# Global heads scored between the last projections, V as weights, and the second norm in PSUM, in an eight-core transformer block

## Chip, cores, metric

One Trainium2 chip, all 8 cores, no traffic between them: each core computes 256 of the 2048 rows of the output. The time is device microseconds of the slowest core; the engines are TensorE (PE), VectorE (DVE), ScalarE (ACT), GpSimd (POOL) and SyncE (SP, which here only issues transfers). All data are float32; products are made in three passes of float32r parts (high×high, high×low, low×high).

## The reference

```python
mod = (silu(c) @ wmod)                     # six rows of 512: sa, ca, ga, sb, cb, gb
ga, gb = sign * max(|.|, 0.25)
h = layernorm(x) * (1 + ca) + sa           # x: 2048 x 512
q, k, v = h Wq^T, h Wk^T, h Wv^T           # 32 heads of 64; rope on q and k
# heads 0..29: blocks of 256 queries see themselves and 128 keys before, causal
# heads 30, 31 (global): causal over all 2048 keys
x = x + ga * (softmax(q k^T / 8) v Wo^T + bo)
h = layernorm(x) * (1 + cb) + sb
g = silu(h w_gate) * (h w_up)              # 512 -> 2048
g = the two largest of each four in |g| kept, the others zero
x = x + gb * (g w_down)
```

## The kernel before

A core owns two tiles of 128 rows (queries) and numbers the 16 tiles of the sequence as slots, its own the last two. Each engine has its own program, written out by hand; semaphores join them, and every order below is that of the source.

**Units.** Most of the work is a list `SIDE` of units, each a product or transposition into one of three PSUM banks in turn (`bank(u)`), so a unit waits until the unit three before it is read (`side_read`). ("T", k, c) turns a chunk of the normed rows of group k; ("G", k, j) projects k and v of the global heads for two slots, ("KT", k) turns those keys; ("Q"/"K"/"V", o, t) projects eight heads for a tile; ("TK"/"TQ", p) turns keys or queries of pair p; ("O", o, t) is the output projection of octet o; ("AG",) turns the result of the global heads; ("MR", i) spreads a gate. PE computes a unit, ACT writes its float32r high half, DVE the low half or rope's products, POOL rope's sum. `BEFORE` lists those ahead of the global stage.

**Weights** come in 1 MB units by `STREAM`: SP loads one (`load`, L114) when the one two before it in the ring is split, ACT writes high halves (`high`, L125), POOL low halves (`low`, L137), two instructions each. `GLOBAL_SPLITS` puts those of K1, Q1 and V1 between the global steps; `PAIR_SPLITS` puts two into each pair of local heads.

**Global stage.** Four rows (head × own tile), r = 0..3, of four chunks of 512 keys. Per chunk: scores (`g_scores_chunk`, L853, 64 rows of the array), mask and row maximum (`g_row_max`, L1163), exponential with sum (`g_exponents`, L625), four transposes (`g_turn`, L863), high half (`g_weights_high`, L633), low half (`g_weights_low`, L1172), values (`g_values`, L876: turned probabilities are the weights, V moves, 128 columns). Scores of row r+1 stand between the turns of row r; `ps_s` and `ps_p` have two banks each, so turn n waits for the low half of n-2. `g_output` (L1185, L1187) divides and adds V's two halves into `ag_tok`.

**Pairs.** 15 pairs of local heads follow, each with two or three projection units; PE is full there. ("AG",) stands in the last pair.

**End of attention.** O(3, t) is built in parts. `residual(t)` multiplies by the gate and adds into `x1`; the statistics of tile 0 are followed by `last_sums(1)`, `last_low(1)`, then square root (ACT L758, behind `last_high(1)`), reciprocal, scaling (L1336), transposes (PE L1008), four scalings by the modulation (L1342) and splits into `ffn_hi`, `ffn_lo` (`v_tok` in the profile). Tile 1's residual is also here. Then a block ends: all engines meet.

**FFN.** `stage_ffn` norms tile 1 (statistics, root L1445, scaling L1589, `turn_second` L1482, L1593, high L1452, low L1596) while PE computes gate and up of tile 0 (L1501). ACT's order is root, split of u1, silu, high half. DVE then multiplies (`members`, L1545) and selects two of four (`select`, L1557 to L1570). POOL splits beside it (`SHARED`: one half by POOL, one by DVE, L144).

Of the kernel before, what the change touches and what calls it, by code (L numbers as in the profile page):

```python
# [31 lines left out]
D = 64  # L32
# [29 lines left out]
def f32(ap):  # L62
    return ap.bitcast(F32)
# [7 lines left out]
class Weights:  # L71
# [75 lines left out]
    def wait_split(self, pe, u):  # L147
        pe.wait_ge(self.lo_done, self.low_count(u))
        if u in SHARED:
# [13 lines left out]
NORM_AFTER = {("T", k, 3): k + 1 for k in range(GROUPS - 1)}  # L163
G_ROWS = 4
G_STEPS = G_ROWS * 4

GLOBAL_SIDE = {-1: [("V", 0, 2)], G_STEPS - 2: [("TK", 0)], G_STEPS - 1: [("TQ", 0)]}
# [35 lines left out]
SIDE = (BEFORE + [u for s in range(-1, G_STEPS) for u in GLOBAL_SIDE.get(s, [])]  # L203
# [3 lines left out]
HIGHED = [u for u in SIDE if u[0] in ("T", "G", "V", "KT", "QT", "AG", "TK", "TQ")]  # L207
# [43 lines left out]
PAIR_SPLITS, _queue = {}, []  # L251
# [5 lines left out]
GLOBAL_SPLITS = {4 * (_i // 2 + 1) + _i % 2: [(_u, _i % 2)] for _i, _u in enumerate(_u for _u in ("K1", "Q1", "V1") for _ in range(2))}  # L257
SPLIT_BEFORE = {("T", 2, 3): ["V0"]}
# [10 lines left out]
def stage_attention(nc, hold, wmod, x_groups, c_rep, rope, masks, bo_rep, w, modc, ident, own):  # L269


    with ExitStack() as keep:
# [22 lines left out]
        g_den = sb("g_den", [P, 2, 4], F32, hold)  # L295
        ag_tok = sb("ag_tok", [P, OWN, P], F32, hold)
# [5 lines left out]
        with ExitStack() as first:  # L302
# [14 lines left out]
            with ExitStack() as rows:  # L317
                prob_g = sb("prob_g", [P, 2, TOK], F32, rows)
                ptg_hi = sb("ptg_hi", [P, PT_RING, GT * P], F32R, rows)
                ptg_lo = sb("ptg_lo", [P, PT_RING, GT * P], F32R, rows)  # L320

# [26 lines left out]
        banks = [keep.enter_context(nc.psum_tensor(f"side{i}", [P, 512], F32)) for i in range(3)]  # L348
# [11 lines left out]
        g_scores, g_max, g_min, g_exp, g_sum, g_rden = sem("g_scores"), sem("g_max"), sem("g_min"), sem("g_exp"), sem("g_sum"), sem("g_rden")  # L360
        g_pt, g_pt_hi, g_pt_lo, g_pv, g_half, g_out = sem("g_pt"), sem("g_pt_hi"), sem("g_pt_lo"), sem("g_pv"), sem("g_half"), sem("g_out")
# [3 lines left out]
        mod_loaded, mod_done = [sem(f"mod_loaded{i}") for i in range(2)], sem("mod_done")  # L365
# [13 lines left out]
        def g_bank(r):  # L379

            return ps_o if r % 2 else bank(("TQ", 0))

        def g_row(r):
            return divmod(r, 2)
# [1326 lines left out]
```

## Time and profile before

| | |
|---|---|
| median of 3 runs | 393.56 us (393.21 to 415.35) |
| the profiled execution | 391.57 us |
| its span, core 1 (slowest of 386.1 to 389.7) | 389.7 us |
| granted PE clock, mean of that core | 0.966 |
| global stage, first scores to last values | 94.2 to 134.3 us |
| first matmul of the FFN | 303.33 us |

The profile shows one execution on the slowest core. Times in rows are us from the span's start unless marked ns. PE's records overlap, since matmuls are pipelined: their starts tell more than their sums. A row's bracket gives the idle time of its engine before it and what ended it.

### The profile page before, as it was taken

What the parts mean: (1) busy time and instruction counts of PE and PEld (TensorE: products, weight loads), DVE (VectorE), ACT (ScalarE), POOL (GpSimd) and SP (SyncE); (2) the same over time, 40 slices, a digit from 0 to 9 for tenths busy, and PEclk for the clock granted to TensorE, in tenths of its full rate; (3) what the DMA queues carried; (4) which work ended last, traced back from release to release, by engine and by line L of the source; (5) the groups of instructions that cost most, each with busy time, mean ns of one, the idle gap of its engine ahead of it and who ended that gap; (6) DMA issues with size and microseconds to landing.
All of it is one profiled execution on the core that took longest, in us unless ns stands there. A gap on an engine that the chain in (4) does not pass through costs nothing. (4 is left out here: it accounts for less than half of the span.)

```text
span 389.4 us, 5983 instructions; the slowest of 8 cores (386.1 to 389.7 us)
## 1 busy us (share of the span) xinstructions
PE 337.3 (87%) x1943; PEld 279.8 (72%) x1943; DVE 286.3 (74%) x743; ACT 231.1 (59%) x466; POOL 157.8 (41%) x95
## 2 busy tenths in 40 slices
PE   0439869699999999999999999999893897989896
PEld 0339757678688868888888888888681685778684
DVE  1863764654576588889988899888875499798974
ACT  3465665632678757786777778888662536363310
POOL 0037171711036423745273727556674224253200
PEclk9999988999999999999999999999996688899999
DMA  7999261110003291442008215433314570502001
GB/s 172 302 319 303 61 205 64 49 61 0 1 2 108 37 328 72 131 167 82 2 7 291 87 29 151 169 109 110 109 50 167 187 246 0 215 17 93 0 3 54
DMA packets 12127, 44.36 MB, mean 114 GB/s; under 512 B 1088, under 2 KB 4160, under 8 KB 8640
## 3 DMA queue, kind: packets, MB, share of 16 engines
q1 hardware_dynamic: 10944, 39.78, 31.1%
q10 hardware_dynamic: 1152, 4.19, 3.7%
q8 instruction: 16, 0.26, 0.3%
q14 instruction: 15, 0.12, 0.1%
HBM read 43.45 MB, written 0.52 MB: 113 GB/s over the span
## 5 line engine op out<-in xcount | busy, mean ns | idle before, releaser
L137 POOL TENSOR_TENSOR w_lo<-w_raw,w_hi 128x1024 fp32r<-128x1024 f32 (+1 forms) x39 | 88.4, 2284 | 84.7 <-ACT w_hi L125 67.8
L770 PE MATMUL side<-w_hi,hT_hi 128*128 128x512 f32 (+3 forms) x152 | 41.8, 400 | 11.8 <-DVE hT_lo L1122 7.2
L694 ACT ACTIVATE prob<-prob,negmax 128x256 f32<-128x256 f32 (+1 forms) x60 | 33.4, 561 | 15.7 <-DVE negmax L1219 15.7
L125 ACT ACTIVATE w_hi<-w_raw 128x1024 fp32r<-128x1024 f32 (+1 forms) x40 | 38.8, 1008 | 5.2 <-DMA w_raw<-wq 5.2
L770 PE MATMUL side<-w_lo,hT_hi 128*128 128x512 f32 (+3 forms) x152 | 38.6, 378 | 0.0
L770 PE MATMUL side<-w_hi,hT_lo 128*128 128x512 f32 (+3 forms) x152 | 38.6, 378 | 0.0
L770 PEld LDWEIGHTS side<-w_hi,hT_hi 128*128 128x128 f32 x152 | 26.4, 203 | 16.2 <-DVE hT_lo L1122 7.5
L1219 DVE CUSTOM_DVE_ANT_0 prob<-ps_s,mask_sb 128x256 f32<-128x256 f32 (+1 forms) x60 | 26.9, 486 | 12.1 <-PE ps_s L912 12.0
L653 ACT ACTIVATE pt_hi<-ps_p 128x512 fp32r<-128x512 f32 (+2 forms) x44 | 21.4, 523 | 18.0 <-PE ps_p L932 18.0
L770 PEld LDWEIGHTS side<-w_hi,hT_lo 128*128 128x128 f32 x152 | 28.4, 200 | 4.7
L770 PEld LDWEIGHTS side<-w_lo,hT_hi 128*128 128x128 f32 x152 | 28.4, 200 | 4.6
L479 POOL TENSOR_TENSOR k_tok<-rope_parts 128x512 f32<-128x512 f32 (+1 forms) x12 | 14.7, 1221 | 38.3 <-DVE rope_parts L1044 38.3
L788 PE MATMUL side<-ident,xg 128*128 128x128 f32 x64 | 11.4, 317 | 18.7 <-ACT xg L547 13.8
L137 POOL TENSOR_TENSOR w_lo<-w_late_raw,w_hi 128x1024 fp32r<-128x1024 f32 x6 | 15.3, 2556 | 25.6 <-ACT w_hi L125 25.6
L1224 DVE TENSOR_TENSOR pt_lo<-ps_p,pt_hi 128x512 fp32r<-128x512 f32 (+2 forms) x44 | 24.9, 593 | 0.4 <-ACT pt_hi L653 0.4
L1041 DVE TENSOR_TENSOR rope_parts<-side,rope_sb 128x512 f32<-128x512 f32 (+2 forms) x29 | 16.8, 578 | 10.0 <-PE side L770 7.5
L788 PEld LDWEIGHTS side<-ident,xg 128*128 128x128 f32 x64 | 8.5, 161 | 20.5 <-issue 13.8
L932 PE MATMUL ps_p<-ident,prob 128*128 128x128 f32 x150 | 21.3, 272 | 0.7 <-DVE prob L1238 0.7
L963 PE MATMUL ps_o<-pt_hi,v_tok 128*128 128x256 f32 (+1 forms) x84 | 20.5, 284 | 1.3 <-DVE pt_lo L1224 1.3
L963 PE MATMUL ps_o<-pt_lo,v_tok 128*128 128x256 f32 (+1 forms) x84 | 20.0, 279 | 0.0
L932 PEld LDWEIGHTS ps_p<-ident,prob 128*128 128x128 f32 x150 | 17.6, 140 | 2.7 <-issue 1.1
L1501 PE MATMUL ps_u<-w_hi,v_tok 128*128 128x512 f32 x64 | 18.5, 419 | 0.0
(211 smaller groups left out, 905.7 us busy)
## 6 DMA issues: line engine op xcount, KB each, us to landing
xg<-x_groups SPq DMA_DIRECT2D x16, 256.0 KB, 8.1
w_raw<-wo SPq DMA_DIRECT2D x4, 1024.0 KB, 5.2
w_raw<-wq SPq DMA_DIRECT2D x3, 1024.0 KB, 11.4
w_raw<-wk SPq DMA_DIRECT2D x3, 1024.0 KB, 9.7
w_raw<-wv SPq DMA_DIRECT2D x3, 1024.0 KB, 4.9
w_late_raw<-wd SPq DMA_DIRECT2D x3, 1024.0 KB, 7.4
w_mod<-wmod SPq DMA_DIRECT2D x4, 512.0 KB, 9.7
rope_sb<-wmod ACTq DMA_DIRECT2D x4, 512.0 KB, 6.2
```

The source lines that it names most:

```text
L125: self.nc.scalar.activation(self.parts(u)[0][:, part, 0:n], raw[:, part, 0:n], ACT.Copy).then_inc(self.hi_done, 1)
L137: self.nc.gpsimd.tensor_tensor(self.parts(u)[1][:, part, 0:n], self.raw_place(u)[0][:, part, 0:n], f32(self.parts(u)[0][:, part, 0:n]), AL ...
L653: nc.scalar.activation(hi, src, ACT.Copy).then_inc(pt_high, 1)
L694: nc.scalar.activation(row, row, ACT.Exp, bias=negmax[:, c:c + 1], scale=-1.0, accum_out=den[:, c:c + 1]).then_inc(exped, 1)
L770: last = nc.tensor.matmul(out, left[a][:, c, left_cols], right[b][:, c, right_cols], start=(k == 0), stop=(k == 3 * n_chunks - 1))
L788: last = nc.tensor.transpose(out[:, i * P:(i + 1) * P], xg_tile(k, i)[:, c * P:(c + 1) * P], ident[:, :])
L932: last = nc.tensor.transpose(out[:, b * P:(b + 1) * P], prob[:, hd, block * P:(block + 1) * P], ident[:, :])
L963: last = nc.tensor.matmul(ps_o[:, out + q0:out + OWN * P], v_tok[o % 2][:, t, 2 * (j % 4) + hd, :], pt[:, p0:p0 + OWN * P - q0], start=(n ...
L1041: nc.vector.tensor_tensor(t1, src, cos, ALU.mult)
L1219: nc.vector.tensor_tensor_reduce(row, src, mask[:, m0:m1], NEG_SCALE, 3e38, ALU.add, ALU.min, negmax[:, c:c + 1]).then_inc(row_max, 1)
L1224: nc.vector.tensor_tensor(lo, src, f32(hi), ALU.subtract).then_inc(pt_low, 1)
L1501: last = nc.tensor.matmul(out_bank[t][:, :], a[:, c, cols], b[:, c, :], start=(k == 0), stop=(k == 3 * HC - 1))
```

## The change

- **Lead.** The last units of `BEFORE` and eight score steps ("S", tile, chunk) form `G_LEAD`. A step scores one chunk for both heads, the two heads' passes alternating on rows 0 to 63 and 64 to 127 of the array. All 16 row maxima come before the turns, in four buffers (`prob_g10` is an added 8 KB), and there is one minimum per tile and head pair.
- **Exponentials.** Eight for tile 0 of both heads, in a row; then those of tile 1 between the turns.
- **Turns.** 16 turns, each of two slots × two tiles of one head, over four banks; turn n waits for the low half of n-4. Values: V's halves are the weights, up to 256 columns move, both heads into `ps_o`, one above the other half.
- **Result.** ACT copies `ps_o`, DVE adds the halves, and the reciprocals of the sums are spread, turned by PE ("AG" at turn 14) and multiplied. The high half of it stays at its place in the last pair, the low half goes to POOL.
- **Splits.** K1 behind T(3,3), Q1 behind G(3,1), V1 in pair 0.
- **Norm of tile 0.** The residual stays in PSUM (`ps_p[1]`), statistics and scaling read it there, `last_sums(1)` and `last_low(1)` come after the scaling; the root's table is loaded by a root of `eps` ahead of `last_copied(1)`; ACT copies the residual to `x1` later.
- **Tile 1** is gated, added and normed in the FFN's block, in the bank of O(3,1), which becomes `ps_d[0]`. `turn_second` stands after four matmuls of u0. POOL does g1's second half there, and waits for the second tile's low half before u1's. d0's load moves into the block's SP program, ahead of the late ones.

```diff
-          ("T", 3, 0), ..., ("T", 3, 2), ("T", 3, 3), ("V", 0, 0), ("G", 3, 0), ("G", 3, 1), ("V", 0, 1), ("KT", 3)]
+          ("T", 3, 0), ..., ("T", 3, 2), ("T", 3, 3)]
+G_LEAD = [("V", 0, 0), ("S", 0, 3), ("G", 3, 0), ("S", 0, 0), ("G", 3, 1), ("S", 0, 1), ("V", 0, 1), ("S", 1, 3), ("KT", 3),
+          ("S", 1, 0), ("S", 1, 1), ("S", 0, 2), ("S", 1, 2), ("V", 0, 2)]
-GLOBAL_SIDE = {-1: [("V", 0, 2)], G_STEPS - 2: [("TK", 0)], G_STEPS - 1: [("TQ", 0)]}
+G_TURNS = 16
+G_SIDE = {9: [("TK", 0)], 11: [("TQ", 0)], 14: [("AG",)]}
-PAIR_SPLITS, _queue = {}, []
+PAIR_SPLITS, _queue = {}, [("V1", _h, ("V", 0, 2)) for _h in range(2)]
-SPLIT_BEFORE = {("T", 2, 3): ["V0"]}
+SPLIT_BEFORE = {("T", 2, 3): ["V0"], ("T", 3, 3): ["K1"], ("G", 3, 1): ["Q1"]}
...
+                def g_scores_step(qt, ch):
+                    if i >= 2:
+                        pe.wait_ge(g_max, 2 * (i - 1))
+                    for m, (a, b) in enumerate(((qg_hi, kg_hi), (qg_hi, kg_lo), (qg_lo, kg_hi))):
+                        for hd in range(2):
+                            rows = slice(D * hd, D * hd + D)
+                            last = nc.tensor.matmul(g_score_bank(i, hd)[:, 0:width], a[rows, ...], b[rows, ...], ...)
+                def g_turn(n):
+                    pe.wait_ge(g_exp, G_EXPS.index((hd, 1, n % 8 // 2)) + 1)
+                    if n >= 4:
+                        pe.wait_ge(g_pt_lo, n - 3)
+                    for b, (t, qt) in enumerate(g_blocks(n)):
+                        last = nc.tensor.transpose(g_turn_bank(n)[:, b * P:(b + 1) * P], prob_g[hd][qt][...], ident[:, :])
+                def g_values(n):
+                        for m, pt in enumerate((ptg_hi, ptg_lo)):
+                            last = nc.tensor.matmul(ps_o[:, out + queries[0] * P:out + OWN * P], vg[:, t, hd, :],
+                                                    pt[:, n % PT_RING, p0:p0 + len(queries) * P], ...)
...
+                    if u == ("S", 0, 2):
+                        for hd, qt, ch in G_EXPS[0:8]:
+                            g_exponent(hd, qt, ch)
+                for ch in range(2):
+                    g_exponent(0, 1, ch)
+                for n in range(G_TURNS):
+                    g_weights_high(n)
+                    if n % 2 == 1 and n // 2 + 2 < 8:
+                        hd, ch = divmod(n // 2 + 2, 4)
+                        g_exponent(hd, 1, ch)
+                nc.scalar.activation(both[:, :, :], ps_o[...], ACT.Copy).then_inc(g_copied, 1)
...
+                nc.scalar.activation(std[:, 1:2], eps[:, 0:1], ACT.Sqrt)
+                act.wait_ge(n_step, 2)
+                nc.scalar.activation(std[:, 0:1], mv[:, 0, 1:2], ACT.Sqrt, bias=eps[:, 0:1]).then_inc(n_std, 1)
                 last_copied(1)
                 last_high(1)
-                nc.scalar.activation(std[:, 0:1], mv[:, 0, 1:2], ACT.Sqrt, bias=eps[:, 0:1]).then_inc(n_std, 1)
+                nc.scalar.activation(x1[:, 0, :], ps_p[1][:, :], ACT.Copy)
...
-                nc.vector.bn_stats(stats[:, 0, :], x1[:, 0, :])
+                nc.vector.bn_stats(stats[:, 0, :], ps_p[1][:, :])
-                last_sums(1)
-                last_low(1)
-                nc.vector.tensor_scalar(yacc[:, 0, :], x1[:, 0, :], mv[:, 0, 0:1], rstd[:, 0:1], ...)
-                residual(1)
+                nc.vector.tensor_scalar(yacc[:, 0, :], ps_p[1][:, :], mv[:, 0, 0:1], rstd[:, 0:1], ...)
+                last_sums(1)
+                last_low(1)
...
+                w.load(sp, "d0")
                 for u in LOADED_LATE:
                     w.load(sp, u)
+                w.low(pool, "g1", (1,))
+                pool.wait_ge(n_low, 1)
                 for u in SHARED:
                     w.low(pool, u, (0,))
+                act.wait_ge(n_step, 3)
+                nc.scalar.activation(x1[:, 1, :], ps_d[0][:, :], ACT.Copy).then_inc(x_copied, 1)
                 split(-1)
+                dve.wait_ge(last_sum_done, 1)
+                nc.vector.tensor_tensor(ps_d[0][:, :], ps_d[0][:, :], gates[:, 0, :], ALU.mult)
+                nc.vector.tensor_tensor(ps_d[0][:, :], ps_d[0][:, :], x1[:, 1, :], ALU.add)
+                nc.vector.bn_stats(stats[:, :], ps_d[0][:, :]).then_inc(n_step, 1)
```

## Rows read from the trace of the kernel before

**Rows 1.** The page: busy us of each engine, share of the span, instructions.

```profile
PE 335.7 (86%) x1943; PEld 278.5 (71%) x1943; DVE 286.2 (73%) x743; ACT 231.2 (59%) x466; POOL 157.9 (41%) x95
```

**Rows 2.** Stretches: from:to, length, busy us by engine, granted PE clock, DMA share, GB/s.

```profile
94.20:134.70 40.50, 38.51 (x262) 32.40 (x261) 26.47 (x72) 29.05 (x60) 14.26 (x6) 1.00 0.10 29
85.50:94.20 8.70, 8.70 (x61) 7.85 (x60) 2.99 (x9) 1.37 (x3) 1.47 (x2) 1.00 0.01 2
...
294.00:296.00 2.00, 0.00 (x0) 0.00 (x0) 0.82 (x2) 1.10 (x2) 2.00 (x2) 0.65 0.00 0
...
308.00:310.00 2.00, 2.00 (x11) 1.63 (x11) 0.92 (x3) 0.60 (x1) 0.00 (x0) 0.93 1.04 291
```

**Rows 3.** Waits from 94.2 to 134.7 us: waiter <- releaser, us, times, longest.

```profile
DVE ptg_lo L1172 <- ACT ptg_hi L633: 7.8, 10, 1.5
```

**Rows 4.** Groups by line, same stretch: shapes, count, busy us, mean ns, idle before.

```profile
L625 ACT ACTIVATE prob_g<-prob_g,negmax 128x512 f32<-128x512 f32 (+1 forms) x16 | 11.2, 702 | 0.4 <-DVE negmax L1167 0.4
...
L1163 DVE CUSTOM_DVE_ANT_0 prob_g<-ps_s,mask_sb 128x512 f32<-128x512 f32 (+1 forms) x16 | 10.2, 669 | 3.8 <-PE ps_s L853 3.8
...
L633 ACT ACTIVATE ptg_hi<-ps_p 128x512 fp32r<-128x512 f32 (+1 forms) x16 | 9.3, 578 | 4.9 <-PE ps_p L863 4.9
...
L125 ACT ACTIVATE w_hi<-w_raw 128x1024 fp32r<-128x1024 f32 x6 | 6.3, 1053 | 0.0
```

**Rows 5.** Timeline, global stage and pair 0: start, us, engine, line, operation [idle before].

```profile
101.62 0.73 ACT L625 ACTIVATE prob_g<-prob_g,negmax 128x512 f32<-128x512 f32 x1 [0.40 <-DVE negmax L1167]
...
102.55 0.42 PEld L863 LDWEIGHTS ps_p<-ident,prob_g 128*128 128x128 f32 x4 [0.36 <-ACT prob_g L625]
...
104.36 0.58 ACT L633 ACTIVATE ptg_hi<-ps_p 128x512 fp32r<-128x512 f32 x1
...
104.72 0.42 PEld L863 LDWEIGHTS ps_p<-ident,prob_g 128*128 128x128 f32 x4 [0.36 <-ACT prob_g L625]
...
104.96 0.69 DVE L1172 TENSOR_TENSOR ptg_lo<-ps_p,ptg_hi 128x512 fp32r<-128x512 f32 x1 [1.55 <-ACT ptg_hi L633]
105.42 0.60 ACT L633 ACTIVATE ptg_hi<-ps_p 128x512 fp32r<-128x512 f32 x1 [0.49 <-PE ps_p L863]
...
134.44 0.28 PE L912 MATMUL ps_s<-k_lo,q_hi 64*128 64x256 f32 x2
...
134.91 0.41 DVE L1219 CUSTOM_DVE_ANT_0 prob<-ps_s,mask_sb 128x256 f32<-128x256 f32 x1
```

**Rows 6.** Timeline, end of attention and the FFN's first matmuls.

```profile
290.94 0.69 DVE L1328 BATCH_NORM_STATS2 stats<-x 128x6 f32<-128x512 f32 x1
...
293.52 1.28 ACT L758 ACT_TABLE_LOAD   x1
...
295.35 1.57 DVE L1336 TENSOR_SCALAR yacc<-x,mv,rstd 128x512 f32<-128x512 f32 x1
...
296.97 1.12 PE L1008 MATMUL ps_p<-ident,yacc 128*128 128x128 f32 x4 [4.10 <-DVE yacc L1336]
...
303.33 2.04 PE L1501 MATMUL ps_g<-hT_hi,v_tok 128*128 128x512 f32 x4 [3.97 <-PEq L416]
```

**Rows 7.** Timeline, start of the FFN.

```profile
304.48 1.99 ACT L125 ACTIVATE w_hi<-w_raw 128x1024 fp32r<-128x1024 f32 x2
...
304.81 0.55 DVE L1589 TENSOR_SCALAR yacc<-x,f_mv,f_rstd 128x512 f32<-128x512 f32 x1
...
305.60 2.37 POOL L137 TENSOR_TENSOR w_lo<-w_raw,w_hi 128x1024 fp32r<-128x1024 f32 x1 [8.97 <-ACT w_hi L125]
...
311.15 0.69 DVE L1596 TENSOR_TENSOR v_tok<-f_h,v_tok 128x512 fp32r<-128x512 f32 x1 [0.70 <-ACT v_tok L1452]
...
312.89 0.68 DVE L1545 TENSOR_TENSOR f_h<-ps_u,f_silu 128x512 f32<-128x512 f32 x1
```

**Rows 8.** The chain that ended last, one row of it: start, us, what.

```profile
316.84 2.33 DVE f_rank L1566
```

**Rows 9.** DMA issues: queue, count, KB each, median us from issue to landing.

```profile
rope_sb<-wmod ACTq DMA_DIRECT2D x4, 512.0 KB, 6.1
```

More of the change, by code:

```diff
@@ L346, in stage_attention @@
         ffn_hi, ffn_lo = [ffn_parts[:, i * HC * OWN * P:(i + 1) * HC * OWN * P].rearrange("p (c n) -> p c n", c=HC) for i in range(2)]
-        banks = [keep.enter_context(nc.psum_tensor(f"side{i}", [P, 512], F32)) for i in range(3)]
+        banks = [(hold if i == NUMBER[AFTER[-1]] % 3 else keep).enter_context(nc.psum_tensor(f"side{i}", [P, 512], F32)) for i in range(3)]
+        last_sums = banks[NUMBER[AFTER[-1]] % len(banks)]
         ps_s = [keep.enter_context(nc.psum_tensor(f"ps_s{i}", [P, 512], F32)) for i in range(2)]
@@ L503, in _ @@
                         w.low(pool, "K0")
-                for s in range(-1, G_STEPS):
-                    for u in GLOBAL_SIDE.get(s, []):
+                for u in G_LEAD:
+                    if u[0] != "S":
                         side(u)
-                    for name, h in GLOBAL_SPLITS.get(s, []):
-                        w.low(pool, name, (h,))
                 for j in range(LAST):
@@ L526, in _ @@
                     w.low(pool, name, (h,))
-                (name, h, _), (other, last_h, _) = PAIR_SPLITS[PAIRS]
-                w.low(pool, name, (h,))
                 gated_residual(1)
-                w.low(pool, other, (last_h,))
-                for u in AFTER:
-                    side(u)
+                w.low(pool, "g1", (0,))
             @block.scalar
@@ L880, in _ @@
[L880 to L897 removed]
+                    last.then_inc(last_sum_done if u == AFTER[-1] else side_done, 1)
@@ L898, in _ @@
+                for u in BEFORE:
+                    side(u)
+                for u in G_LEAD:
+                    if u[0] == "S":
+                        g_scores_step(u[1], u[2])
+                    else:
+                        side(u)
+                for n in range(G_TURNS):
+                    g_turn(n)
+                    if n >= 2:
+                        g_values(n - 2)
+                    for u in G_SIDE.get(n, []):
                         side(u)
-                g_values(G_ROWS - 1, 2)
@@ L990, in _ @@
                 pair_scores(LAST, 1)
-                side(("AG",))
                 values(LAST - 1)
@@ new lines, in g_sums @@
+                def g_sums():
+                    dve.wait_ge(g_copied, 1)
+                    for hd in range(2):
+                        rows, others = slice(hd * D, hd * D + D), slice(D - hd * D, 2 * D - hd * D)
+                        nc.vector.tensor_tensor(ag[rows, :], ps_o[rows, hd * OWN * P:(hd + 1) * OWN * P], both[others, hd, :], ALU.add).then_inc(g_out, 1)
+                dve.wait_ge(mask_loaded, 16)
+                for u in G_LEAD:
+                    if u[0] == "S":
+                        g_row_max(u[1], u[2])
+                    else:
+                        side(u)
@@ L1211, in pair_max @@
+                for n in range(G_TURNS):
+                    g_weights_low(n)
+                    if n == 12:
+                        g_inverses()
+                    for u in G_SIDE.get(n, []):
+                        if u == ("AG",):
+                            continue
+                        side(u)
+                g_sums()
+                side(("AG",))
                 def pair_max(j, qt, hd):
@@ L1311, in _ @@
                 weights_low(LAST - 1, 2)
-                side(("AG",))
                 inverses(LAST, 1)
@@ L1483, in turn_second, with gate_up @@
                     last.then_inc(n_turned, 1)
-                def gate_up(n, kind, tiles=range(OWN)):
+                TURN_SECOND_AT = 4
+                def gate_up(n, kind, tiles=range(OWN), between=None):
                     name = f"{kind}{n}"
```

296 lines of the change are left out of this document (125 added, 171 removed), and 4 rows, old and new, of tables (BEFORE, PAIR_UNITS).

## Prediction, made before the changed kernel was run

> **What bounds the kernel now.** I read the page's busy shares first: TensorE (PE) has work in 86% of the span and VectorE (DVE) in 73% [rows 1]. That is an average over unlike stages, so the stages come next. The change touches three: the two global heads (94.2 to 134.7 us), the end of attention (290 to 303 us) and the start of the FFN.
>
> The global stage is bound by a relay, not by an engine. In 40.5 us DVE is busy 26.5, ScalarE (ACT) 29.1, and PE shows 38.5 that its pipelined records overstate [rows 2]. The waits say who waits: DVE stands 7.8 us for the high halves of the turned weights from ACT [rows 3]. ACT's queue there holds 16 exponentials of 0.70, 16 high halves of 0.58 and six weight splits of 1.05, and the splits (6.3 us) have nothing to do with the global heads [rows 4]. One turn is a chain over three engines: turn on PE, 0.70 from its first weight load to ACT's start; high half; 0.6 later the low half on DVE, 0.69 long; then values on PE [rows 5]. Before, two PSUM banks hold turns in flight and scores of the next row come between.
>
> The end of attention is a chain too. In 294 to 296 us PE did nothing and its granted clock fell; the mean of 294 to 296 is 0.65, and at 308 to 310 it is still 0.93 [rows 2]. The reader sees why: the statistics of tile 0 are at 290.94, then ACT loads a table only at 293.52, the scaling on DVE takes 1.57 and ends at 296.92, and PE's transposes start at 296.97 [rows 6]. The second tile's projection, residual and norm follow, and the FFN starts at 303.33 at half clock (1.2 of 2.4 GHz: four matmuls of 512 columns span 2.04 us).
>
> **The change, part by part.**
>
> *Lead (scores between projection units).* PE: two heads' passes lie side by side, two 256-column matmuls in 0.28 us [rows 5], so eight steps of some 0.70 take 5.5 us where 16 took 11. This frees PE, which wasn't the limit, and by itself gains nothing. DVE: the 16 row maxima of 0.67 stay [rows 4], but 14 instead of 4 now stand ahead of the first exponential. Ten more are 6.7 us; from 85.5 to 94.2 DVE was busy only 3.0 of 8.7 us [rows 2], and it idled in most of what followed. Laying the units end to end (each row maximum behind its scores, V(0,0)'s high half behind the two splits of K1, some 2 us on ACT) I get the first exponential at 103.4 us instead of 101.62 [rows 5]. Bounds: 101.6 (all hidden) and 105. The splits of K1 and Q1 (four on ACT, four on GpSimd, POOL) move there, where ACT was busy 1.4 of 8.7 us: hidden; without that cover 4.2 us. V1's two go to pair 0, whose ACT has room; V1's load issues earlier, and the load of Q2 waits in SP's queue for V1's low half, V2's behind it; Q2 isn't needed before pair 2, so I cost this at 0, with 2 us as the other end.
>
> *Exponentials, then turns.* Eight exponentials (5.6 us) and V(0,2)'s copy (0.6) put the ninth at 109.6, and PE starts 0.93 after that (101.62 to 102.55 [rows 5]): 110.55. The unit V(0,2) ends on PE at about 105.6. So PE idles some 5 us in a place where it never did.
>
> *Sixteen turns.* ACT per two turns: two high halves and one exponential at back-to-back spacing, 0.5+0.5+0.7, so at least 0.85 a turn. The relay with four banks: 0.70, 0.6, 0.75, values 0.44, over three turns, also some 0.85. Placing the first ten turns by these spacings gives a period of 1.9 per two, 0.95 a turn (range 0.85 to 1.15). High half 0 at 111.25, plus 15×0.95, plus 0.5 for the copies of the first pair's K and Q: high half 15 at 126.0. Then 1.3 for its low half, 0.6 for the last values, 0.65 for the copy to SBUF, 0.88 for the two half-wide sums, 0.42 for the multiplication by the turned inverses: the first row maximum of pair 0 at 129.7 instead of 134.91 [rows 5]. That is 5.2 us earlier. Values with V as weights cost PE the same columns; the three tiny operations for the inverses (0.8) lie in DVE's slack of 0.3 a turn.
>
> *Cold start of the turns.* After an idle of 4 us (292.9 to 297.0) PE's four transposes span 1.12 us at half clock [rows 6]. With the idle of 5 us a turn needs 0.85 instead of 0.42 and its values the same. In the FFN the full clock came back about 5 us after work began at 303.33 (0.93 as mean of 308 to 310 [rows 2, 6]). Placing turns so for 5 us delays the chain by 1.0 us (0 to 2.5).
>
> *Pair 0.* PE has K1's first unit ready earlier than DVE wants it: +0.6. But the modulation rows are loaded by ACT's queue, now behind the copy, and land 6.1 us later [rows 9]: -0.4. AG's operations leave the last pair: up to 0.6, taken as 0. The pairs between are full on PE and only shift. Global part: 5.2-1.0+0.2 = **4.4 us** (1 to 7).
>
> *End of attention.* The square-root table is loaded before it is needed. Statistics end at 291.84 as before, then 0.3 on ACT, 0.16, and the scaling, now out of PSUM, which I take at 0.69, DVE's time for 512 columns out of PSUM as in the low half of [rows 5] (0.55 [rows 7] to 1.57 are the ends): done at 293.1 instead of 296.92. This also pushes the sums and low half of tile 1 to 294.4 (from 293.83); the last product follows to 295.2, the four scalings to 295.8, ACT and DVE to 296.7, the next block 0.3 later: FFN at 297.0, **6.3 us** earlier. PE never stops for 4 us, so the FFN may start at full clock. POOL gives up half a split of g1, else it would end at 296.7 too.
>
> *Start of the FFN.* Here part goes back. Gate product, residual, statistics (3×0.73), aggregate, root, reciprocal, scaling now stand inside the block: y is ready 3.6 us after its start, where it was 2.0. PE has tile 0's gate and four matmuls to do meanwhile. But ACT then has the copy of x (0.6), u1's split (2.0 [rows 7]), the silu table (1.28, as in [rows 6]) and silu before it can take the high half of the second tile: 305.0, ended 305.6; low half on DVE by 306.4. Before, the same low half ended at 311.84 and the products followed at 312.89 [rows 7]: 5.4 earlier. What is late next is ACT's queue, not PE, which stands 3 us. Further, u1's low half on POOL, done at 305.60 to 307.97 before [rows 7] while DVE idled, now waits for that low half and runs beside the selection.
>
> One rank step of DVE that normally lasts a fraction of a microsecond took 2.33 beside a POOL split [rows 8]. I charge 1.0 us (0 to 2.3). The Trainium skill ("SBUF — State Buffer", SBUF: two separate sides) says that GpSimd and DVE share a port pair that one instruction holds to its end, the other fully blocked. By that rule alone, with POOL first, the charge would be the upper end, 2.3; the row agrees in kind.
>
> d0's load goes from 296.7 to behind g1's last low half (about 299.4), ahead of the late loads in SP's queue; it is wanted at about 310, so it is hidden, and the late ones are delayed 3 us against a slack of over 8. FFN part: 5.4-1.0 = **4.4 us** (2.5 to 6).
>
> **Sum.** 4.4+4.4 = 8.8. The profiled span is 389.7, the profiled execution 391.57: 382.8. The median of the runs, 393.56, is 2.0 above it: **384.8 us**, 2.2% less. For the likeliest case alone, 382.5 to 388.
>
> **Rivals.**
> 1. *The global stage gives nothing* (all exponentials of the first rows behind all scores cost what the relay wins): for it, PE's idle of 5 us and a first turn 8 us later than before; against it, 27 us for 16 turns before and 15 by my spacing. Then 393.6-4.4 = 389.2. Chance 0.17.
> 2. *The FFN swallows the earlier norm*: ACT's queue and POOL's splits collide with the selection, DVE's long chain. Then only the global part, 389.2, or 388 if a little is left. Chance 0.13.
> 3. *Everything stays hidden*: no cold clock, POOL out of the way, 0.85 a turn. 1.0+1.5+1.0 more: 381.3. Chance 0.12.
> 4. *Slower: PE stays at half clock through the turns.* Then turn and values take 1.73 us, 16 of them 27.7 against 15.2, so 12.5 are lost: 393.6+12.5-5.2-4.4 = 396.5. It decides once the half clock lasts more than 12 turns (9.6 us won, 0.78 lost in each). Against it: at 303.33 PE worked its way out in 5 us. The Trainium skill ("TensorE: Matmul & The Clock Gate", HAM oscillation) describes such a clock falling again at each pause; by it the loss would recur at every gap. Chance 0.05.
> Left for my forecast: 0.53.
>
> **From cases to numbers.** The range 380.8 to 389.6 holds the forecast, rival 3 and most of 1 and 2. Two per cent, about what a measurement of this kernel can tell from no change, is 385.7. Forecast and rival 3 fall below it with 0.7 and nearly 1: 0.49 faster. Slower by 2% needs rival 4 beyond 401: 0.03, with 0.02 for what I haven't seen. The rest, 0.46, is within 2%.
>
> **What would show it.** First exponential at 103 to 104, first turn near 110.5 with a low granted clock, high halves 0.95 apart, pair 0's first row maximum near 130; a transposing PE near 293.2; the FFN's first matmul earlier than 303.33 by both parts, near 292.6; products of the FFN 9 to 10 us ahead of 312.9, and the selection with a POOL split inside. Wrong would be: turns over 1.3 apart, a scaling of 1.5 out of PSUM, an idle DVE before the first product of the FFN beyond 4 us, or pairs longer than before by late loads.

## The result, and the profile after

The changed kernel takes 387.96 us, median of four executions (387.64 to 389.09). Its ratio to the kernel before on the same chip is 0.9875, 95% interval 0.9848 to 0.9903: about 4.9 us less, within 2%. The forecast was 384.8 us, 8.8 less; the measured time lies inside its range. Measured twice more, on two chips, the ratio was 0.9867 and 0.9851, so the gain is real: 4.9 to 5.9 us. Executions in which one or more cores stand some 15 to 20 us longer at a lower clock, two of the first four of before and none of after, are left out of every ratio.

The page of the changed kernel (slowest core: core 6) answers to [rows 1]; the second line is the granted clock in 40 slices:

```profile
PE 330.9 (86%) x1883; PEld 274.0 (71%) x1883; DVE 287.3 (75%) x730; ACT 232.4 (60%) x470; POOL 160.1 (42%) x96
PEclk9959998999889999999999999999899898888887
```

PE's busy share is what it was, so the shares tell nothing again. The last eight digits of the clock do: most are 8, down to the end. Before, they were 9 at the end, and the 8s stood a little earlier:

```profile
PEclk9999988999999999999999999999996688899999
```

**The global stage.** Timeline of core 6, the rows that answer to [rows 5]: a DVE stop, the first exponential, the first turn, pair 0's first row maximum.

```profile
97.65 0.69 DVE L1142 TENSOR_TENSOR v_tok<-side,v_tok 128x512 fp32r<-128x512 f32 x1 [2.12 <-ACT v_tok L614]
104.44 0.72 ACT L636 ACTIVATE prob_g<-prob_g,g_neg 128x512 f32<-128x512 f32 x1 [4.49 <-DVE g_neg L1177]
111.22 1.19 PE L884 MATMUL ps_s<-ident,prob_g 128*128 128x128 f32 x8 [3.42 <-ACT prob_g L636]
131.35 0.41 DVE L1226 CUSTOM_DVE_ANT_0 prob<-ps_s,mask_sb 128x256 f32<-128x256 f32 x1
```

And PE's windows there (length, busy, granted clock, DMA share, GB/s), which answer to [rows 2]:

```profile
core 6: us, PE busy (x), PEclk, DMA share, GB/s
102.00:104.00 2.00, 2.00 (x12) 0.50 0.00 0
110.00:112.00 2.00, 0.78 (x7) 1.00 0.00 0
112.00:114.00 2.00, 1.98 (x10) 0.52 0.04 8
114.00:116.00 2.00, 2.00 (x13) 0.63 0.00 0
116.00:118.00 2.00, 2.00 (x21) 1.00 0.00 0
```

The first exponential is 1.0 later than forecast on this core's time: DVE stood 2.12 us, until the projection V(0,1) was done. The clock is at half (0.50) once in the score steps, and low again in the first turns, behind PE's pause of 3.42.

**Pair 15 and the end of attention**, which answers to [rows 6]: PE's pause, POOL's low half of AG, POOL's gated residual and a DVE subtraction beside it, the statistics, the scaling, the transposes.

```profile
275.38 0.35 PE L976 MATMUL ps_o<-pt_hi,v_tok 128*128 128x256 f32 x1 [1.67 <-DVE pt_lo L1231]
276.14 0.86 POOL L543 TENSOR_TENSOR aT_lo<-ag,aT_hi 128x256 fp32r<-128x256 f32 x1 [3.70 <-ACT aT_hi L758]
276.97 1.39 POOL L538 TENSOR_TENSOR yacc<-yacc,gates 128x512 f32<-128x512 f32 x1
277.14 1.50 DVE L1260 TENSOR_TENSOR aT_lo<-aT,aT_hi 128x256 fp32r<-128x256 f32 x1
...
288.04 0.70 DVE L1334 BATCH_NORM_STATS2 stats<-ps_p 128x6 f32<-128x512 f32 x1
289.52 0.81 DVE L1340 TENSOR_SCALAR yacc<-ps_p,mv,rstd 128x512 f32<-128x512 f32 x1
290.39 0.66 PE L1020 MATMUL ps_p<-ident,yacc 128*128 128x128 f32 x4 [0.44 <-DVE yacc L1340]
```

The scaling out of PSUM takes 0.81 (0.69 assumed), and PE's transposes start 2.35 behind the start of the statistics, where it was 6.03 [rows 6].

**The start of the FFN**, which answers to [rows 7] and [rows 8]: a POOL split and a DVE operation that reads PSUM beside it, then the second tile's low half, POOL's half of u1, PE's first matmuls of that tile, first and last step of the selection, POOL's half of d0.

```profile
294.13 2.40 POOL L137 TENSOR_TENSOR w_lo<-w_raw,w_hi 128x1024 fp32r<-128x1024 f32 x1 [3.40 <-POOLq L436]
294.14 0.70 DVE L1600 TENSOR_TENSOR side<-side,gates 128x512 f32<-128x512 f32 x1 [0.33 <-PEq L436]
...
302.88 0.69 DVE L1617 TENSOR_TENSOR v_tok<-f_h,v_tok 128x512 fp32r<-128x512 f32 x1 [2.86 <-ACT v_tok L1463]
303.65 3.30 POOL L137 TENSOR_TENSOR w_lo<-w_raw,w_hi 128x1024 fp32r<-128x1024 f32 x1 [7.12 <-DVE v_tok L1617]
303.72 2.05 PE L1516 MATMUL ps_g<-hT_hi,v_tok 128*128 128x512 f32 x4 [3.26 <-DVE v_tok L1617]
306.00 1.89 DVE L1573 TENSOR_TENSOR f_ge<-f_mag 128x384 bf16<-128x384 f32 x3 [0.70 <-ACT f_mag L1436]
309.63 3.13 DVE L1586 SCALAR_TENSOR_TENSOR f_h<-f_rank,f_h 128x128 f32<-128x128 bf16 x4
309.75 2.46 POOL L137 TENSOR_TENSOR hT_lo<-w_raw,hT_hi 128x1024 fp32r<-128x1024 f32 x1 [2.80 <-ACT hT_hi L125]
```

**Where the time went.** Cores stand up to 7 us apart behind their first loads, so two spans can't be compared stage by stage. But from ScalarE's high half of the third KT unit on (81.10 on core 1 before, 80.33 on core 6 after, ahead of everything that is changed) the stages repeat closely. The table has each stage as the difference of the starts of two rows, as the median of the eight cores of each profiled execution; the forecast column is the prediction's steps, put against the same rows. "Pair 15" below is the stage from the last row maxima to the statistics, and a "product" of the FFN is DVE's multiplication of gate and up of one tile.

```
stage                                             before   after  change  forecast
third KT's high half -> first exponential          20.53   23.73   +3.20   +1.8
-> first turn on PE                                 0.94    6.78   +5.84   +6.2
-> pair 0's first row maximum                      32.36   20.60  -11.76  -12.2
-> pair 1's                                         9.58    8.83   -0.75   -0.2
-> last pair's last row maxima                    133.90  133.69   -0.21    0
-> statistics of the second norm's first tile      12.58   14.19   +1.61    0
-> FFN's first matmul                              12.39    6.10   -6.29   -6.3
-> first product of the FFN                         9.72   10.90   +1.18   +0.9
-> second product                                   8.26    9.09   +0.83   +1.0
-> second tile of chunk 0 in its high half         10.18   10.20   +0.02    0
-> end: cores at clock 1.00 to the end           57.0-58.4  58.1-58.3   
        cores at clock 0.81 to the end             none   61.5-61.6
```

The lines above the last add up to -6.3; the prediction's give -8.8. Two terms are off by more than a microsecond, +1.4 in the lead and +1.6 in pair 15. The rest is the last line: four cores of this execution ran the second half of the FFN at 0.81, none in the profile of before (where six cores stood at that level as well, four for 15.1 us from 316 on and two for 5.7, and then rose again). For the two slowest cores the rows add up: the common row 0.8 earlier, then 8.4 won up to the FFN, 1.8 lost in its three stages and 3.3 in the last one, 4.1 us in all, as the spans of 389.7 and 385.6 say. Windows of two cores of one die in the same execution, the same columns:

```profile
core 0: us, PE busy (x), PEclk, DMA share, GB/s
360.00:370.00 10.00, 10.00 (x44) 0.81 0.00 0
...
core 2: us, PE busy (x), PEclk, DMA share, GB/s
360.00:370.00 10.00, 10.00 (x47) 1.00 0.00 0
```

### The profile page after: what moved, and what is told of

Same layout as the page of the kernel before. It is cut to its first block and busy times, and to the rows that moved or that the text cites. A ratio compares the mean times of both kernels' runs of the same rounds, so it can differ in the third digit from the quotient of the medians.

```text
span 385.6 us, 5845 instructions; the slowest of 8 cores (381.3 to 385.6 us)
## 1 busy us (share of the span) xinstructions
PE 330.9 (86%) x1883; PEld 274.0 (71%) x1883; DVE 287.3 (75%) x730; ACT 232.4 (60%) x470; POOL 160.1 (42%) x96
## 5 line engine op out<-in xcount | busy, mean ns | idle before, releaser
L137 POOL TENSOR_TENSOR w_lo<-w_raw,w_hi 128x1024 fp32r<-128x1024 f32 (+1 forms) x39 | 89.4, 2313 | 60.1 <-ACT w_hi L125 33.0
L710 ACT ACTIVATE prob<-prob,negmax 128x256 f32<-128x256 f32 (+1 forms) x60 | 33.4, 561 | 14.2 <-DVE negmax L1226 14.2
L499 POOL TENSOR_TENSOR k_tok<-rope_parts 128x512 f32<-128x512 f32 (+1 forms) x12 | 15.1, 1258 | 64.1 <-DVE rope_parts L1056 64.1
L791 PE MATMUL side<-w_hi,hT_lo 128*128 128x512 f32 (+3 forms) x152 | 37.5, 369 | 0.0
L1226 DVE CUSTOM_DVE_ANT_0 prob<-ps_s,mask_sb 128x256 f32<-128x256 f32 (+1 forms) x60 | 26.9, 486 | 10.5 <-PE ps_s L925 10.5
```

What stands on the lines that cost most here:

```text
L137: self.nc.gpsimd.tensor_tensor(self.parts(u)[1][:, part, 0:n], self.raw_place(u)[0][:, part, 0:n], f32(self.parts(u)[0][:, part, 0:n]), AL ...
L710: nc.scalar.activation(row, row, ACT.Exp, bias=negmax[:, c:c + 1], scale=-1.0, accum_out=den[:, c:c + 1]).then_inc(exped, 1)
L791: last = nc.tensor.matmul(out, left[a][:, c, left_cols], right[b][:, c, right_cols], start=(k == 0), stop=(k == 3 * n_chunks - 1))
L1226: nc.vector.tensor_tensor_reduce(row, src, mask[:, m0:m1], NEG_SCALE, 3e38, ALU.add, ALU.min, negmax[:, c:c + 1]).then_inc(row_max, 1)
```

## The experiments

**1. The kernel before again.** No edit.

> The kernel before once more, for its spread: spans and granted clocks of the eight cores over several executions. Theory A (the 0.81 clock in the second half of the FFN came with the change): cores of this kernel keep a mean clock of 0.955 to 0.975 as in its profile, none at 0.94, and the FFN from its first matmul to the end of the span takes 85 to 86.5 us on every core. Theory B (0.81 there is luck that falls on any kernel): some cores show 0.94 and an FFN of 88 us or more. Ratio 1.00 either way.

Ratio 1.003 (0.991 to 1.0151). All cores were at 1.00 in the last 42 us, and the last stage took 58.3 to 58.8. Neither theory is told by that: no profile of runs 1 to 4, on one chip, shows 0.81 to the end, so run 13 came back to it. As medians the stages up to the FFN repeated to 0.05 us (53.83, 12.58, 12.38 for the global stage, pair 15 and the norm); one core lost 5 us between pairs 1 and 15.

**2. The global part alone.**

The end of attention and the FFN are those of before; for instance, on POOL:

```diff
                 for name, h, _ in PAIR_SPLITS[LAST]:
                     w.low(pool, name, (h,))
+                (name, h, _), (other, last_h, _) = PAIR_SPLITS[PAIRS]
+                w.low(pool, name, (h,))
                 gated_residual(1)
-                w.low(pool, "g1", (0,))
+                w.low(pool, other, (last_h,))
```

> Only the global part (four rows, V as weights, AG early), the end of attention and the FFN as before. Working theory: pair 0's first row maximum at 130 to 131.5, pair 15 loses 1.1 to 1.6 us at half clock since AG's transposes left the pause of PE there, so the FFN's first matmul comes 2.5 to 3.3 us earlier than before and the time is 390.5 (ratio 0.992). Rival 1 of the prediction (the global stage gives nothing): 393.5. If pair 15 stays at full clock: 389.0.

Ratio 0.9944 (0.9875 to 1.0012): 2.2 us less, if that. First exponential 23.71, global stage 51.46 in place of 53.83, pair 15 14.17 on five cores and 13.28 on three, first matmul of the FFN 219.88 behind the third KT unit against 222.26: 2.4 earlier. The part wins 3.3 up to the last row maxima and pair 15 gives back 0.7 to 1.6, although nothing there but AG was changed (0.7 of the 1.6 is taken up by the norm behind it, 11.65 in place of 12.39). Rival 1, that the stage gives nothing, falls by the rows; the ratio alone, whose interval reaches 1, would not tell it.

**3. The end of attention and the FFN alone.**

The kernel before with every edit from `banks` and `last_sums` on that belongs to the norm, its second tile in the FFN, and the orders of POOL and SP there; the global stage and AG are those of before. For instance, on ScalarE:

```diff
-                last_copied(1)
-                last_high(1)
                 act.wait_ge(eps_ready, 1)
+                nc.scalar.activation(std[:, 1:2], eps[:, 0:1], ACT.Sqrt)
```

> Only the end of attention and the start of the FFN changed, the global stage as before. Working theory: the FFN's first matmul 6.3 us earlier than before, the first product of the FFN 5.3 earlier, 4.4 after the selection; pair 15 stays at full clock (AG's transposes are at their old place). If the rest of the FFN keeps its clock of 1.0 the time is 389.2 (ratio 0.989). If an FFN that starts warm runs into 0.81 for its second half, as after does on four cores, 3 us more: 392 (ratio 0.996).

No ratio came of it (a single comparable execution, 390.33), but the profile is plain: pair 15 12.60, norm 6.10, first product 10.48, second 9.1 to 9.2 behind it (9.6 on one core). Expected were 5.3 and 4.4 at the two products; the rows give 12.39-6.10-(10.48-9.72) = 5.5 and 4.6. Rival 2, that the FFN swallows the earlier norm, falls. And pair 15's loss belongs to the global part.

**4. Two transposes back in pair 15's pause.**

```diff
+                pe.wait_ge(a_done, 2 * (LAST - 1))
+                for i in range(2):
+                    nc.tensor.transpose(ps_o[:, i * P:(i + 1) * P], ident[:, :], ident[:, :])
                 values(LAST - 1)
```

> After, with two transposes of the identity (results overwritten, nothing else changed) on PE between the last scores and the values of the last pair but one, where AG's two transposes stood before. If the pause without them is what dropped the granted clock to 0.5 in pair 15: clock 1.0 there on all cores, the first residual 1.1 to 1.6 us earlier, the FFN too, time 386.5 (ratio to before 0.983). If the clock falls for another reason: no change, 388.0.

Ratio 0.9802 (0.9718 to 0.9886), 387.88 us. Pair 15 took 13.28 on all eight cores (14.19 after). PE's windows of after on core 6, then of this kernel on core 4, the same columns, with its pause:

```profile
275.00:277.00 2.00, 1.62 (x10) 0.73 0.80 332
277.00:279.00 2.00, 2.00 (x10) 0.50 0.00 0
```

```profile
274.84 0.36 PE L981 MATMUL ps_o<-pt_hi,v_tok 128*128 128x256 f32 x1 [1.30 <-DVE pt_lo L1238]
275.00:277.00 2.00, 2.00 (x18) 1.00 0.51 213
277.00:279.00 2.00, 2.00 (x10) 1.00 0.00 0
```

The clock was the cause of 0.9 us, less than the 1.1 to 1.6 expected: 0.7 stay against the 12.58 of before, so there is a second cause behind it.

Without the transposes the fall is likely, not certain. Of the 80 cores in the ten profiles of kernels that lack them, 49 were at 0.50 in pair 15 and 31 at 1.00 with the same order of work there (seven of eight in run 7, six of eight in run 11). With two transposes in the pause, here and in runs 12 and 15, none of 24 cores fell, and none of the 32 of before and run 3. What decides between the cores stays open.

**5. The changed kernel again.**

> The changed kernel once more. Stages measured from the row of the third KT unit's high half: first exponential +23.7, pair 0's first row maximum +51.0 to +51.6, FFN +213.8 to +214.4, all as in its first profile. Open is the last stretch of the FFN, from the second selected transpose's high half to the end: 58.2 us on cores at full clock. Theory B (the 0.81 of four cores was that execution's or that chip's): every core at 58.2 to 59 here, clock 1.00 after 335 us. Theory A (it comes with the change): again some cores at 61.5 and 0.81.

Ratio 0.9867 (0.9811 to 0.9923). The stages repeat: 23.71, 51.37, 14.19, 6.10, 10.97, 9.08. Four cores ran at 0.81 to the end (61.2 to 61.6 us), four at full clock (57.7 to 58.3).

**6. u1's split later.** ScalarE's queue was what the prediction named as late in the FFN.

```diff
                 nc.scalar.activation(x1[:, 1, :], ps_d[0][:, :], ACT.Copy).then_inc(x_copied, 1)
-                split(-1)
...
                             magnitudes(0)
+                            split(-1)
```

and VectorE's half of the split behind `select(0)`.

> After, with u1's two splits on ScalarE behind the magnitudes of the first selection instead of ahead of the silu table, and VectorE's half of its low part behind the first selection. If ScalarE's queue is what holds the second tile of the FFN: its high half 2.0 us earlier, PE's wait of 3.3 us down to 1.3, the first product 2.0 earlier (8.5 to 9 us behind the FFN's first matmul in place of 10.5), the whole 2 us less. If VectorE or POOL hold it: under 0.5.

Ratio 0.9874 (0.9804 to 0.9943): nothing won. The first product did come earlier, 7.45 to 9.88 in place of 10.5 to 11, so ScalarE's queue did hold it. But the second came 11.73 behind the first in place of 9.08, on all cores. Core 1, POOL's splits of u1 and d0 and DVE's selection:

```profile
300.63 2.40 POOL L137 TENSOR_TENSOR w_lo<-w_raw,w_hi 128x1024 fp32r<-128x1024 f32 x1 [7.53 <-ACT w_hi L125]
303.12 2.42 POOL L137 TENSOR_TENSOR hT_lo<-w_raw,hT_hi 128x1024 fp32r<-128x1024 f32 x1
300.70 5.05 DVE L1577 TENSOR_TENSOR f_rank<-f_ge 128x128 bf16<-128x128 bf16 x4
305.78 1.00 DVE L1582 TENSOR_TENSOR f_rank<-f_rank,f_ge 128x128 bf16<-128x128 bf16 x4
```

Four small steps, 0.63 us when alone (row 298.03 under run 15), took 5.05: the time of both POOL splits, from one to the end of the other. The DVE operation at 294.14 of after (0.70) runs beside a POOL split too and loses nothing; its first input is in PSUM. The Trainium skill ("SBUF — State Buffer", SBUF: two separate sides) says that GpSimd and DVE lock a shared port pair against each other when the DVE operation has two SBUF inputs, and the GpSimd one reads SBUF, or when the DVE one runs in a 2-port mode. By that rule the rank steps wait and the PSUM ones don't: the trace agrees in both.

**7. PE kept at work ahead of the turns.**

```diff
+                for i in range(13):
+                    nc.tensor.matmul(ps_o[:, :], qg_hi[0:D, 0:P], kg_hi[0:D, 0:4 * P], start=True, stop=True)
                 for n in range(G_TURNS):
                     g_turn(n)
```

> After, with thirteen matmuls of 512 columns into the still unused output bank on PE between V(0,2) and the first turn (results overwritten), where PE stood for 3.4 us. If the pause is what drops the clock to 0.52 and 0.63 in the first 4 us of the turns: clock 1.00 there, from the first turn to pair 0's first row maximum 19.2 us in place of 20.1 to 21.1 (1.0, what the prediction charged for the cold start, to 1.9). If ScalarE's queue sets the pace of the turns anyway: under 0.3.

Ratio 0.9783 (0.9704 to 0.9862). From the first turn to pair 0's first row maximum 19.13 on seven cores (19.91 on the eighth), against 19.8 to 21.3 on the cores of after. Core 4:

```profile
111.00:113.00 2.00, 1.53 (x12) 1.00 0.00 0
```

So the cold start is real and costs 0.7 to 2.1 us a core, 1.75 in the median of run 5, where one core (19.14) escaped it without any matmuls. And 19.13 is the turns' time by the prediction's spacings, 19.15 without the cold start; high half 15 starts 14.64 behind high half 0, where 14.75 were forecast.

**8. AG's low half on VectorE.**

```diff
-                pool.wait_ge(ag_high, 1)
-                nc.gpsimd.tensor_tensor(chunks(slice(PAIRS, PAIRS + 1))[2][:, 0, :], ag[:, :], f32(chunks(slice(PAIRS, PAIRS + 1))[1][:, 0, :]), ALU.subtract).then_inc(ag_low, 1)
                 gated_residual(0)
...
                 last_outputs_low(outputs_of(LAST - 1)[0])
+                dve.wait_ge(ag_high, 1)
+                nc.vector.tensor_tensor(chunks(slice(PAIRS, PAIRS + 1))[2][:, 0, :], ag[:, :], f32(chunks(slice(PAIRS, PAIRS + 1))[1][:, 0, :]), ALU.subtract).then_inc(ag_low, 1)
```

> After, with AG's low half on VectorE in a place where it idled, instead of POOL ahead of the gated residual. If the collision of POOL with VectorE's subtraction (1.50 us in place of 0.42) is a part of what pair 15 lost: that subtraction at 0.42 and the stretch from the last row maxima to the norm's statistics 13.3 to 13.6 in place of 14.2, the rest of the loss being PE's clock. If the clock alone is the loss: 14.2 unchanged.

Ratio 0.9852 (0.9809 to 0.9896). The subtraction is back at 0.41 (core 4):

```profile
275.31 0.41 DVE L1258 TENSOR_TENSOR aT_lo<-aT,aT_hi 128x256 fp32r<-128x256 f32 x1
```

Four cores still took 14.2 (core 0: clock 0.50 in 277 to 279); the four others (core 4: 1.00 there) took 12.60, not 13.28. So pair 15 lost to two causes that lie beside each other: the clock alone is 1.6, POOL's collision alone 0.7, and both together are no more than the clock. That is why run 4, which removed the clock's part alone, won only 0.9.

**9. POOL without its wait.**

```diff
                 w.low(pool, "g1", (1,))
-                pool.wait_ge(n_low, 1)
```

> After, with one wait of POOL taken out (its low half of u1 no longer waits for the second tile's low half; what it reads and writes is guarded by its other waits). If the collision of u1's split on POOL with the first selection is the 0.85 us that the selection lost: the split at 300.4 to 302.8 on the time of core 6, while VectorE idles, f_ge back to 1.10 from 1.89, and the keeping step out from under d0's split (0.90 in place of 3.13), so the second product comes 2 to 3 us earlier: 6 to 7 us behind the first in place of 9.08 to 9.18. If PE sets the second product: under 0.5 less.

Ratio 0.9823 (0.9773 to 0.9872). Core 3:

```profile
300.26 2.38 POOL L137 TENSOR_TENSOR w_lo<-w_raw,w_hi 128x1024 fp32r<-128x1024 f32 x1 [3.05 <-ACT w_hi L125]
307.23 1.09 DVE L1572 TENSOR_TENSOR f_ge<-f_mag 128x384 bf16<-128x384 f32 x3 [0.70 <-ACT f_mag L1435]
309.02 3.11 DVE L1581 TENSOR_TENSOR f_rank<-f_rank,f_ge 128x128 bf16<-128x128 bf16 x4
309.63 2.41 POOL L137 TENSOR_TENSOR hT_lo<-w_raw,hT_hi 128x1024 fp32r<-128x1024 f32 x1 [6.99 <-ACT hT_hi L125]
```

u1's collision is gone (1.09 in place of 1.89), d0's is not. It lies on the second four rank steps here (3.11; 1.00 alone). That is no new place: on core 3 of after, whose clock at the start of the FFN was as low as here, the same steps and the same split stand so:

```profile
311.55 2.44 POOL L137 TENSOR_TENSOR hT_lo<-w_raw,hT_hi 128x1024 fp32r<-128x1024 f32 x1 [1.46 <-ACT hT_hi L125]
311.74 3.10 DVE L1582 TENSOR_TENSOR f_rank<-f_rank,f_ge 128x128 bf16<-128x128 bf16 x4
```

In both kernels that split starts 3.8 us behind the first product. On core 6 of after it started 5.1 behind it and fell on the last step (3.13) instead. The second product comes 8.27 to 8.29 behind the first on six cores, not 6 to 7. That is the figure of before, whose selection held d0's split too (the row of 2.33 in [rows 8]), so the 0.83 that the selection lost was this wait of POOL.

**10. u1's split first in the FFN**, where ScalarE stood idle, without POOL's wait.

```diff
+                split(-1)
                 act.wait_ge(n_step, 2)
```

and VectorE's half behind `select(0)`, as in run 6.

> After, with u1's high halves as ScalarE's first work in the FFN (it stood idle there for 2.4 us), POOL's half right behind, and VectorE's half after the first selection. Nothing then runs on POOL beside the selection before d0's split. If the start of the FFN is held by ScalarE's queue and by POOL beside VectorE: first product 7.5 us behind the FFN's first matmul in place of 10.5 to 11, the second 6 to 8 later, together 4 to 6 us less than after. If another limit (PE's own 24 products and u1's arrival) stands close behind: 1 to 2 less.

Ratio 0.9821 (0.9786 to 0.9856). First product 9.64 to 9.91 on seven cores, not 7.5, the second 9.53 behind it: 0.6 less than after at the second, far under 4. With ScalarE out of the way PE's clock is the next limit: those seven had 0.56 to 0.60 as the mean of the first 7 us of the FFN. Six cores each of runs 12 and 15, at 1.00 there, have 7.45 with the same order of work.

**11. V(0,1) behind the scores.**

```diff
-          ..., ("S", 0, 1), ("V", 0, 1), ("S", 1, 3), ("KT", 3), ("S", 1, 0), ("S", 1, 1), ("S", 0, 2), ("S", 1, 2), ("V", 0, 2)]
+          ..., ("S", 0, 1), ("S", 1, 3), ("KT", 3), ("S", 1, 0), ("S", 1, 1), ("S", 0, 2), ("S", 1, 2), ("V", 0, 1), ("V", 0, 2)]
```

and both units' copies behind the high halves of turns 2 and 4 on ScalarE and VectorE.

> After, with V(0,1) moved behind the last score step, and the copies of V(0,1) and V(0,2) behind the high halves of turns 2 and 4. If VectorE's row maxima are the chain to the first exponential and V(0,1) on PE starved them for 2.1 us: first exponential 21.0 to 21.5 us behind the third KT unit's high half in place of 23.7, pair 0's first row maximum 2 to 2.5 earlier (49 in place of 51.2). If ScalarE's 16 exponentials and 16 high halves set the end of the stage: under 0.7 less.

Ratio 0.9744 (0.9679 to 0.981), 383.34 us, the largest gain of one edit. First exponential 20.95 on every core, only 0.4 later than before (the stop of 2.12 is gone, and the unit's own 0.69 on DVE stands later); the stage 46.78 in place of 51.2. Core 0, first exponential and first turn:

```profile
99.82 0.72 ACT L637 ACTIVATE prob_g<-prob_g,g_neg 128x512 f32<-128x512 f32 x1 [3.39 <-DVE g_neg L1179]
106.12 1.09 PE L886 MATMUL ps_s<-ident,prob_g 128*128 128x128 f32 x8 [0.82 <-ACT prob_g L637]
```

It won 4.5 where 2 to 2.5 were expected, since PE's pause before the turns shrank from 3.42 to 0.82 and with it the cold start went: 19.52 to the first row maximum on all eight cores.

**12. All five edits**, with seven matmuls in place of thirteen.

> All edits together: V(0,1) late, seven matmuls of 512 columns ahead of the turns, AG's low half on VectorE, two transposes in the pause of pair 15, u1's splits first in the FFN. If they are independent, by the stages measured so far: pair 0's first row maximum at 47.5 (from 51.2), last row maxima to statistics 12.6 (from 14.2), first and second product of the FFN 4 us earlier: 8 to 10 us less than after, 378 to 381, ratio to before 0.965. If the 0.81 clock over the second half of the FFN takes a share back by making PE the limit there: 381 to 384.

381.39 us, ratio 0.9701 (0.9641 to 0.976). Pair 0's first row maximum at 47.65 and pair 15 at 12.60 are as expected. The FFN gave 3.0 us at the second product where 4 were expected (first product 7.46 on six cores, 9.7 on two), and four cores were at 0.81 to the end, with 60.9 to 62.2 us. The time lies in the range expected for that case. But the seven matmuls now stand in the way of the first turn, 7.20 behind the first exponential in place of 6.30.

```profile
107.00 1.88 PE L907 MATMUL ps_o<-kg_hi,qg_hi 64*128 64x512 f32 x7
108.81 0.98 PE L884 MATMUL ps_s<-ident,prob_g 128*128 128x128 f32 x7
```

**13 and 14. Before and after once more on one chip.**

> The kernel before, beside after on one chip. If the 0.81 clock over the last 50 us of the FFN falls on any kernel: some cores show it here too where the chip shows it for after, their stretch behind the second selected tile 3 us longer (60.5 to 62 in place of 57.2 to 58.6) and their mean clock 0.93 to 0.945 in place of 0.969. If it comes with the change: none here while after shows it in the same call.

> The changed kernel, beside before on one chip. Cores at 0.81 to the end: 61.2 to 61.6 us behind the second selected tile, the others 57.7 to 58.3. Ratio to before 0.985 to 0.99 as in its first two measurements.

The profile of before settles it: four cores are at 0.81 to the end and take 61.7 to 62.0 us in the last stage, four are at 1.00 and take 58.3 to 58.8. Core 2, the same columns:

```profile
350.00:360.00 10.00, 10.00 (x40) 0.81 0.19 70
```

After on that chip: 61.3 to 61.5 on four, 58.2 to 59.1 on four; ratio 0.9851 (0.981 to 0.9891). So the level did not come with the change, and it costs either kernel about 3.3 us. With four cores of either kernel at it in these profiles, the ratio says 5.9 us, near the 6.3 of the stages. Whether after meets it more often stays open.

**15. All but the matmuls.** Runs 4, 8, 10 and 11 together.

> all_five without the seven matmuls ahead of the turns. If they run into the time of the first turn now that PE's pause is short: first turn 6.30 us behind the first exponential as in lead_reordered (7.20 with them), pair 0's first row maximum 46.8 in place of 47.65, the whole 0.9 less, 380.5, ratio to before 0.968. If they kept the turns at full clock: the turns longer by 1 us without them and nothing gained.

380.39 us, ratio 0.9619 (0.9589 to 0.9649): 15 us faster than before, 9 faster than after on that chip (389.38), and the best of all. Global stage 46.77, no cold start without the matmuls, pair 15 12.61; six cores were at 0.81 to the end. FFN of core 0, where PE's stop is 1.37 and nothing runs on POOL beside the selection:

```profile
295.74 1.18 PE L1526 MATMUL ps_g<-hT_hi,v_tok 128*128 128x512 f32 x4 [1.37 <-DVE v_tok L1627]
296.90 1.10 DVE L1583 TENSOR_TENSOR f_ge<-f_mag 128x384 bf16<-128x384 f32 x3 [0.70 <-ACT f_mag L1446]
298.03 0.63 DVE L1587 TENSOR_TENSOR f_rank<-f_ge 128x128 bf16<-128x128 bf16 x4
```

## Why the prediction was wrong, step by step

- *Lead.* Wrong by 1.4. "Laying the units end to end (...) I get the first exponential at 103.4 us" was too early: the chain is DVE's row maxima, and V(0,1), 3 us of PE between two score steps, left DVE idle for 2.12. Run 11 moves that unit and has the first exponential 2.75 earlier. The upper bound named, 105, held.
- *Exponentials, then turns.* Right: 6.78 behind the first exponential, forecast 7.15, and PE did pause, 3.4 us, not 5.
- *Sixteen turns.* Right in mechanism and size: 19.13 in run 7 against 19.15. Rival 4, half clock through all turns, did not come: full clock from 116 on.
- *Cold start of the turns.* Right in kind, mis-sized: 1.0 charged, 0.7 to 2.1 measured, 1.75 in the median of run 5. That the clock had fallen in the score steps already was not foreseen.
- *Pair 0.* 0.75 won where 0.2 were forecast.
- *"AG's operations leave the last pair: up to 0.6, taken as 0."* The step that failed most, and its sign was not in the range. The pause of PE from which two transposes were taken (1.67 us without a break, 1.30 behind them in run 4) dropped the clock in pair 15 on most cores (runs 4 and 8: 1.6 alone), and AG's low half on POOL pushed the gated residual under a DVE subtraction (run 8: 0.7, hidden behind the clock). Together 1.6 lost.
- *End of attention.* Right: norm 6.29 shorter, forecast 6.3; the scaling 0.81 against 0.69 assumed. "The FFN may start at full clock" was half true: three cores stood at 0.80 to 1.00 in its first 7 us, five at 0.56 to 0.59.
- *Start of the FFN.* Right within 0.3: +1.2 and +0.8 where +0.9 and +1.0 were charged. ScalarE's queue (run 6) and POOL beside the selection (runs 6, 9) are both shown as its two holds.
- *Everything behind the selection* was taken as unchanged. For equal clocks that holds: 58.1 to 58.3 lie among the 57.0 to 58.8 of before, 61.5 to 61.6 beside its 61.7 to 62.0. But the sum was made against an execution of before in which no core was at 0.81 to the end, and a kernel's time is that of its slowest core.

By cases: 6.3 of the 8.8 arrived in the stages, 4.9 to 5.9 in the runs. A change of more than 2% had 0.49, one within 2% 0.46; it was the second. Rivals 1 and 2 gave 389.2, nearer to the 387.96 than the forecast, but neither is what happened: both parts gave most of what they were to give. Rival 3, everything hidden at 381.3, did not happen; run 15 is in its region with 380.39, but by another order of work.

## What to carry to other kernels

Before small work is taken off an engine, look at the pause in which it stood: here two transposes with nothing to deliver kept up to 1.6 us of clock. Where row maxima or other DVE steps feed the first use of a stage, no long unit belongs between the matmuls that feed them. And when one queue is relieved, as ScalarE's was in run 6, check first what then falls beside what: here DVE steps with two SBUF inputs beside POOL, which cost more than the queue had.

## What the runs showed of the hardware

- A third level of granted clock, 0.81, held for the last 51 to 55 us on some cores of an execution and not on others of the same die (cores 0 and 1 against 2 and 3), for either kernel, at 3.3 us. It came by pairs of neighbours: in the 12 profiles that have it to the end, it is on 23 of the pairs 0 and 1, 2 and 3, 4 and 5, 6 and 7, and never on one core of a pair alone. No profile of runs 1 to 4, on one chip, had it to the end. The Trainium skill ("TensorE: Matmul & The Clock Gate", Seeing it yourself) tells of a peak-current limiter that takes a whole die to 13/16 when several cores multiply at once. The level agrees with the 0.81; the die doesn't, since pairs of one die differ here, and the measurement decides.
- A DVE operation with one input in PSUM kept its time beside a POOL split (0.70), steps with two SBUF inputs didn't (0.63 became 5.05).
- The global stage, pair 15 and the norm repeated to 0.05 us from chip to chip as medians, and on most cores wherever the clock was the same, while spans scattered by 6 us with the first loads. Differences of rows told a 0.7 us effect that no median of four executions could.
